# Extra identity products on TensorE in the last image's second attention of a vision-transformer tower

**Profile.** The page is one execution under the profiler, slowest core; times in us unless marked ns, Lnnn a source line. Parts: engine busy times, 40 slices in busy tenths (PEclk is TensorE's granted clock), DMA queues, the critical chain, the costliest instruction groups (busy, mean ns, idle before and its releaser), DMA issues.

```text
span 563.3 us, 11890 instructions; the slowest of 8 cores (550.1 to 563.3 us)
## 1 busy us (share of the span) xinstructions
PE 529.8 (94%) x3777; PEld 467.0 (83%) x3777; DVE 334.7 (59%) x1183; ACT 413.3 (73%) x1338; POOL 238.3 (42%) x250
## 2 busy tenths in 40 slices
PE   4356999999999999999999999999999999999988
PEld 4355999999998988888998988799998887787766
DVE  1172355748785755567646774557667566887731
ACT  1426686865996898687887898858877897777873
POOL 5010335342644442244443632246355624756441
PEclk9579799999999999999999999999999999999959
DMA  7979240414300610006014200020000010202000
GB/s 135 189 132 154 62 96 18 101 37 113 98 1 12 150 45 15 13 30 135 9 41 88 68 7 26 1 68 17 28 30 2 30 46 12 67 14 72 26 8 17
DMA packets 31785, 31.21 MB, mean 55 GB/s; under 512 B 9727, under 2 KB 28185, under 8 KB 31531
## 3 DMA queue, kind: packets, MB, share of 16 engines
q1 hardware_dynamic: 31724, 30.45, 23.9%
HBM read 22.88 MB, written 7.55 MB: 54 GB/s over the span
## 4 chain that ended last, share of the span: by engine, by line
PE 86%; DMA 4%; SPq 4%; DVE 3%; ACT 1%; issue 1%; POOL 0%; ACTq 0%; POOLq 0%; DVEq 0%
PE bank_q L980 17%; PE bank_t L1123 11%; PE bank_q L1057 9%; PE bank_c L1138 8%; PE bank_s L1101 8%; PE bank_s L1112 7%; PE bank_c L1149 7%; PE bank_q L950 5%; PE bank_q L1067 5%; PE bank_q L991 5%; PE bank_q L1074 5%; DMA dist<-dist_ext 2%; SPq L755 1%; DMA values<-in_L_attn_rel_emb 1%; DMA dist_ext<-probt 1%
## 5 line engine op out<-in xcount | busy, mean ns | idle before, releaser
L1745 POOL TENSOR_TENSOR prob<-prob,rec 99x394 f32<-99x394 f32 x160 | 140.5, 883 | 207.7 <-DVE rec L1629 119.6
L1262 ACT ACTIVATE prob<-bank_s,negmax 99x197 f32<-99x197 f32 x192 | 79.6, 429 | 20.4 <-DVE negmax L1615 15.4
L1272 ACT ACTIVATE probt<-bank_t 99x396 f32<-99x396 f32 x160 | 78.1, 502 | 12.7 <-PE bank_t L1123 11.1
L1123 PEld LDWEIGHTS bank_t<-ident,prob 99*99 99x99 f32 x640 | 74.0, 170 | 13.0 <-issue 9.1
L1123 PE MATMUL bank_t<-ident,prob 99*99 99x99 f32 x640 | 83.1, 259 | 0.5 <-ACT probt L1272 0.3
L1615 DVE TENSOR_REDUCE negmax<-bank_s 99x2 f32<-99x394 f32 x96 | 51.9, 563 | 33.4 <-PE bank_s L1112 33.0
L1739 POOL TENSOR_TENSOR ss<-ss,eps_pow 128x12 f32<-128x12 f32 (+2 forms) x26 | 59.1, 2273 | 24.3 <-DVE ss L1527 24.2
L1607 DVE CUSTOM_DVE_ANT_0 prob<-bank_s,dist 99x197 f32<-99x197 f32 x128 | 41.3, 360 | 37.2 <-PE bank_s L1101 16.1
L1262 ACT ACTIVATE prob<-prob,negmax 99x197 f32<-99x197 f32 x128 | 57.3, 454 | 5.1 <-DVE negmax L1607 4.9
L1250 ACT ACTIVATE turned_qk<-bank_q,aff 128x197 f32<-128x197 f32 x96 | 44.4, 518 | 21.0 <-PE bank_q L1067 19.9
L1138 PE MATMUL bank_c<-probt,values 99*96 99x198 f32 (+1 forms) x256 | 52.1, 333 | 0.0
(11 more groups left out here) (151 smaller groups left out, 1218.2 us busy)
## 6 DMA issues: line engine op xcount, KB each, us to landing
ximg<-in_x SPq DMA_DIRECT2D x24, 196.0 KB, 4.0
ximg<-in_x SPq DMA_DIRECT2D x24, 189.0 KB, 4.8
v_flow<-v2s SPq DMA_DIRECT2D x10, 391.0 KB
values<-v_flow SPq DMA_DIRECT2D x8, 302.4 KB
values<-v_flow SPq DMA_DIRECT2D x8, 299.4 KB
qk<-in_L_ffn_qkv_w SPq DMA_DIRECT2D x1, 1152.0 KB, 6.8
h0t<-h_flow SPq DMA_DIRECT2D x10, 96.0 KB
out<-h1b SPq DMA_DIRECT2D x10, 96.0 KB, 1.6
```

The source lines that it names most:

```text
L1123: ins = nc.tensor.transpose(bank_t[n % BANKS_T][0:ROWS, kt_ * COLS + r * ROWS:kt_ * COLS + (r + 1) * ROWS], prob[n % 4][:, r, TILE_AT[kt_] ...
L1262: ins = nc.scalar.activation(prob[n % 4][:, r, 0:SEQ], a, ACT.Exp, bias=negmax[n % 4][:, r:r + 1], scale=-1.0 if head.att else 1.0, accum_ ...
L1272: nc.scalar.activation(probt[n % PROBTS][:, :, :].rearrange("p a n -> p (a n)"), bank_t[n % BANKS_T][0:ROWS, 0:2 * COLS], ACT.Copy).then_i ...
L1745: nc.gpsimd.tensor_tensor(pr, pr, rec[n % 4][:, :].unsqueeze(2).to_broadcast([ROWS, TILES, SEQ]), ALU.mult).then_inc(s_prob, 1)
```

**Starting point.**

- measured, median of 3: 565.67 us
- the profiled execution, measured: 565.15 us
- its span, slowest core (spans of all cores 550.1 to 563.3): 563.3 us
- TensorE matmuls busy: 529.8 us, 94%
- ScalarE busy: 413.3 us, 73%
- VectorE busy: 334.7 us, 59%
- GpSimd busy: 238.3 us, 42%
- chain that ended last: 86% TensorE
- mean granted clock, cores 0, 4, 7: 0.964, 0.963, 0.961 (spans 563.3, 559.6, 563.3 us)
- mean granted clock, cores 1, 2, 3, 5, 6: 0.984, 0.979, 0.979, 0.975, 0.975 (spans 550.1, 556.5, 556.2, 555.6, 556.3 us)

**Reference program.**

```python
h = tokens(x)                       # 14x14 patches of 16x16x3 -> 192, class token, positions: 197 rows an image
h = h + attention1(layernorm(h))    # 8 heads of 96, distance bias, softmax
# second attention: 12 heads of 64
qkv = (y @ qkv_w + qkv_b)           # y = layernorm(h)
q, k = layernorm(q), layernorm(k)   # per head
attn = softmax(q * scale @ k.T)
o = attn @ v
o = gates(y) * o                    # 2 shared heads, the top 2 of 10 routed heads
h = h + o @ proj_w + proj_b
```

**Modification.** Six entries `keep_warm` come into TensorE's list. Each waits until the bank of the named head's transposes is free, and then multiplies the 128x128 identity with itself four times into that bank, whose contents the transposes overwrite later.

```diff
-mix:f6.2 score:f6.8 turn_p:f6.6 mix:f6.4 turn_p:f6.7 score:f6.10 mix:f6.6 ft:7.0 turn_p:f6.8 turn_p:f6.9 ft:7.1
-score:f7.0 turn_p:f6.10 ft:7.2 turn_p:f6.11 mix:f6.8 mix:f6.10 score:f7.2 ft:7.3 proj:9.0 turn_p:f7.0 score:f7.4
-ft:7.4 turn_p:f7.1 turn_p:f7.2 score:f7.6 turn_p:f7.3 mix:f7.0 turn_p:f7.4 ft:7.5 score:f7.8 turn_p:f7.5
+mix:f6.2 score:f6.8 turn_p:f6.6 mix:f6.4 turn_p:f6.7 keep_warm:f6.8 score:f6.10 mix:f6.6 ft:7.0 turn_p:f6.8
+turn_p:f6.9 ft:7.1 keep_warm:f6.10 score:f7.0 turn_p:f6.10 ft:7.2 turn_p:f6.11 mix:f6.8 mix:f6.10 score:f7.2
+ft:7.3 proj:9.0 turn_p:f7.0 score:f7.4 ft:7.4 turn_p:f7.1 turn_p:f7.2 keep_warm:f7.3 keep_warm:f7.3
+keep_warm:f7.3 score:f7.6 keep_warm:f7.3 turn_p:f7.3 mix:f7.0 turn_p:f7.4 ft:7.5 score:f7.8 turn_p:f7.5
...
+KEEP_WARM = 4
...
+            def keep_warm(n):
+
+                after(pe, s_pte, n + 1 - BANKS_T)
+                for _ in range(KEEP_WARM):
+                    nc.tensor.matmul(bank_t[n % BANKS_T][:, 0:128], ident[:, 0:128], ident[:, 0:128],
+                                     start=True, stop=True)
...
+                elif what == "keep_warm":
+                    keep_warm(a)
```

**Predicted.** Bound: a loop where ScalarE and VectorE release scores and TensorE stalls. Slowest span 563.3 + 6.2 = 569.5 us, plus 2.4 from span to median gives 571.9; predicted 571.5 us, range 564.8 to 573.5.

**Effect.** Slower: a run takes 1.2% more time than it did.

The changed kernel takes 569.63 us (median of 4 runs, 568.83 to 571.93) against 564.98 us (4 runs): ratio 1.0125, 95% interval 1.0074 to 1.0176. It is slower. One of the four executions before took only 558.92 us; 17 later ones of the same kernel took 562.34 to 568.67, with a median of 565.59, and against that the change costs 4.0 us, or 0.7%, which is also the difference of the two profiled spans. The profiled execution of the changed kernel took 569.12 us, with a span of 567.3 us. In some executions of any of these kernels the cores of a whole die run at a lower clock; ratios, and the medians of the experiments, leave these out, and a ratio need not be the exact quotient of two medians.

What follows compares the result with a forecast made beforehand.

Steps and rivals of the forecast that it cites:

- The waits: Before the scores of f7.6 the group waits for the copy of f7.1, so TensorE's 1.27 us pause becomes 2.5 us.
- The late part: Groups around the scores of f7.6: those scores start 3.9 us later, 4.4 to 4.8 with the fourth group; 4.4 counted.
- The early groups: Groups before the scores of f6.10 and f7.0: each 1.2 us late, 1.8 us of both let through, ScalarE being full.
- The clock: TensorE in the last image's second attention: idle 2.5 us in one piece, so its clock still falls on some core.
- The price before, 6.8 us: TensorE at 1.2 GHz from 537.9 to 551.5 us: costs about 13.6 / 2 = 6.8 us, all the change can win.

**Why the prediction came near, and which of its steps missed.**

**The cause.** The change is slower because its 24 products and the six waits ahead of them lie on the path of every core: 7.2 us, of which the waits are 1.65 us (measured with the products taken out) and the products 5.5 us. What it gives back on the clock is less than that, and only the cores whose clock would have fallen receive it. Those took 43.5 to 45.1 us from the scores of head f6.8 to the end before and 46.4 to 46.7 after: 1.3 to 3.2 us worse, while the cores that had kept the clock lost 7 to 9 us. On the slowest core of the two profiles it is 46.7 - 43.5 = 3.2 us, and 0.7 more because that core reached the stage later (518.0 us against 517.3): the span went from 563.3 to 567.3 us. That is 0.7%; the measured ratio of 1.0125 is larger, with an interval from 1.0074 on, and holds one execution before of 558.92 us, below all 17 later ones.

**The waits: right.** The forecast said that the group before the scores of f7.6 waits for the copy of f7.1 and so makes the pause of 1.27 us one of 2.5. It became 2.43 us, and 2.58 with the waits alone. The late part was forecast at 4.4 us and measured 4.02 up to the scores of f7.6 and 0.54 up to those of f7.8, together 4.6; a product in a row of twelve took 0.24 us where 0.22 was assumed.

**The early groups: under-sized.** The forecast gave each of the two 1.2 us (its own terms, 520.50 + 0.45 + 0.87 against 520.71, make 1.1) and let 1.8 us of both through, on the ground that ScalarE is full there. Measured: 1.44 us up to the scores of f6.10 and 1.31 up to those of f7.0, of which the waits are 0.35 and 0.22 (seen with the products taken out) and each group of four products 1.09 where 0.87 was assumed; only 0.13 us was caught up by f7.2, so 2.6 us stayed. ScalarE was not full: it waited 0.53 us for the maxima ahead of the exponentials of f6.10 before the change and 1.85 us after it, so its work moved with the scores and took in nothing. The sum is 7.2 us instead of 6.2.

**The clock: the step that failed.** The forecast said that the clock would still fall on some core, and it added the whole price of the change to the span of a core whose clock had fallen before, as if a fall would cost as much as ever. It did still fall, on seven of eight cores in the profiled execution; but it came back after about 3.5 us instead of 13.6 or more, and cost 1.3 to 1.6 us. The products brought it back: with the waits alone the same pause was followed by 10.5 to 20.5 us at 1.2 GHz. The forecast asked only whether the fall is prevented, not what the products do once it has happened. The price before, 6.8 us, was over-sized too: it is half of the 13.6 us at the low clock, but over the same work that core was 5.6 us slower than the ones that held. Small operations do not take twice as long at half the clock (a group of scores took 0.85 us at 2.4 GHz and 1.57 us at 1.2, 1.85 times), and at full clock TensorE pauses for 0.23 us before the scores of f7.10, where the slow core does not. That the spans of two cores, 563.3 and 556.5 us, differ by 6.8 as well is chance: the second had also reached this stage 1.3 us earlier.

**The range held by some luck, as errors of opposite sign met.** The clock was taken at 4.0 us too much (its fall cost 1.6 us instead of 5.6), the products and waits at 1.0 us too little, and the later start of the slowest core, 0.7 us, was not in the sum. That left a span of 569.5 us forecast against 567.3, and 571.5 us against 569.63 measured. With the measured terms the slowest span is 563.3 - 5.6 + 7.2 + 1.6 + 0.7 = 567.2 us, against 567.3.

**What the clock was worth.** With one group of four products, 0.9 us inside the 1.27 us pause, written to a bank that is already free, every core took 37.9 us from the scores of f6.8 to the end and the kernel took 561.72 against 565.59 us. So 3.9 us was to be had, not the 5.6 of one core, since the slowest of eight is then a core that merely starts this stage late (at 519.5 us in the profile, against 517.3). With sixteen products in that bank it was 562.88 us, and with the six waits alone, without any product, 569.81 us. So extra products can hold the clock, and waits for a bank that is not yet free are enough to lose what they win. All 24 products in the free bank, or four in the bank that is waited for, were not run.

**The Trainium skill beside the runs.** The Trainium skill, page "TensorE: Matmul & The Clock Gate", Part 1: The HAM clock gate, describes a gate with two levels that follows the recent activity of the engine. The windows here agree: 1.00 and 0.50, and values such as 0.62 where a window has parts of both. The same page, Part 4: PE-mode transpose, says that transposes do not count as busy the way products do. The runs fit that: stretches of transposes, scores and mixes stayed at 1.2 GHz while TensorE showed 20.50 us busy of 20.50. But they hold other small products too, so no run here shows it for transposes alone.

**What to carry to other kernels.**

Filler work that is to hold TensorE's clock must itself wait for nothing: write it to a bank that has long been free, and make it shorter than the pause it fills. A semaphore wait ahead of it holds back all that comes behind it in the list, and it can lengthen the very pause it was meant to close. Price a fallen clock by what the slowest of all cores gains, from the same stretch on cores that kept and lost it, not by half of the time at the low level.

**What the runs showed of the hardware.**

- At 1.2 GHz the engine can be busy without a break for 13.6, 17.5 and 20.5 us in this stage and the clock does not return. With twelve full 128x128 products in a row behind the pause it was back after about 3.5 us on seven cores.
- Whether it falls and stays down after the same pause differs from core to core and execution to execution: 25 of 136 cores (by their mean clock) with 1.27 us (and 0.33 us shortly after), 39 of 56 with a pause of about 2.6 us, none of 112 once it was 0.35 us or nothing. What in the timing decides for one core was not isolated, nor whether it is the shorter pause or the products in it that hold the clock.
- A full product in float32, 128x128 by 128 columns, took 0.24 us in a row of twelve at 2.4 GHz.
